# Longer warming, a second buffer for the halves of h, and a new order of small work in a fused gated block

**Profiler page.** The page is one execution under the profiler, slowest core; times in us unless marked ns, Lnnn a source line. Parts: engine busy times, 40 slices in busy tenths (PEclk is TensorE's granted clock), DMA queues, the critical chain, the costliest instruction groups (busy, mean ns, idle before and its releaser), DMA issues.

```text
span 306.7 us, 5303 instructions
## 1 busy us (share of the span) xinstructions
PE 290.6 (95%) x1422; PEld 141.3 (46%) x1437; DVE 255.6 (83%) x422; ACT 225.2 (73%) x311; POOL 234.6 (76%) x258
## 2 busy tenths in 40 slices
PE   1889999999999999999999999999999999999994
PEld 1445555544544545444334444444444444444453
DVE  5679977879979885799989899998898889887972
ACT  6949687767968756777997797777866886776650
POOL 3454863789888868957678799999889887977862
PEclk9979999999999999999999999999999999999998
DMA  7796787988886997213153635865444433543142
GB/s 251 245 316 208 293 292 275 385 249 260 229 189 138 246 261 315 88 60 87 37 100 71 118 74 120 126 150 98 110 114 109 88 73 79 120 86 87 52 103 106
DMA packets 58886, 49.10 MB, mean 160 GB/s; under 512 B 51119, under 2 KB 51119, under 8 KB 56560
## 3 DMA queue, kind: packets, MB, share of 16 engines
q1 hardware_dynamic: 54304, 35.43, 45.0%
q0 software_dynamic: 4560, 13.40, 12.8%
HBM read 28.35 MB, written 10.00 MB: 125 GB/s over the span
## 4 chain that ended last, share of the span: by engine, by line
PE 79%; DVE 7%; DMA 6%; issue 3%; ACT 2%; POOL 1%; DVEq 0%; ACTq 0%; POOLq 0%
PE banks L627 24%; PE banks L717 17%; PE banks L708 17%; PE banks L729 17%; DMA tern<-h_sb 5%; PE banks L634 2%; PE banks L602 1%; DMA xg<-in_x,gather_at 1%; PE banks L748 1%; DVE bn L1119 1%; POOL w_both L484 1%; DVE h_sb L1134 1%; DVE gu_sb L1138 1%; ACT turned L873 1%; DMA tok<-in_itok_BxS 1%
## 5 line engine op out<-in xcount | busy, mean ns | idle before, releaser
L627 PE MATMUL banks<-w_both,turned 128*128 x348 | 81.5, 383 | 1.4 <-ACT turned L873 0.8
L484 POOL TENSOR_TENSOR w_both<-raw 128x1024 f32<-128x1024 f32 (+1 forms) x32 | 75.0, 2343 | 6.7 <-DVE raw L1236 5.6
L953 ACT ACTIVATE w_both<-w_both,magic,raw 128x1024 f32 (+1 forms) x31 | 38.3, 1234 | 30.9 <-DVE raw L1253 30.9
L717 PE MATMUL banks<-tern,raw 128*128 128x512 bf16 x255 | 60.3, 379 | 0.7 <-DVE raw L1228 0.7
L708 PE MATMUL banks<-tern,raw 128*128 128x512 bf16 x251 | 59.9, 379 | 0.7 <-DVE raw L1236 0.4
L729 PE MATMUL banks<-tern,xg 128*128 128x512 bf16 x232 | 55.6, 379 | 0.5
L627 PEld LDWEIGHTS banks<-w_both,turned 128*128 128x128 f16 x348 | 34.3, 99 | 39.4 <-issue 5.3
L1228 DVE SCALAR_TENSOR_TENSOR raw<-banks,raw 128x1024 f32<-128x1024 f32 x32 | 41.0, 1280 | 8.0 <-issue 7.2
L1236 DVE SCALAR_TENSOR_TENSOR raw<-banks,raw 128x1024 f32<-128x1024 f32 x32 | 40.9, 1277 | 3.7 <-PE banks L717 3.7
L1243 DVE TENSOR_REDUCE raw<-w_both 128x1 f32<-128x1024 f32 (+1 forms) x32 | 38.8, 1211 | 4.0 <-POOL w_both L484 3.6
L717 PEld LDWEIGHTS banks<-tern,raw 128*128 (+1 forms) x256 | 24.9, 98 | 31.3 <-DVE raw L1228 1.6
(11 more groups left out here) (139 smaller groups left out, 412.5 us busy)
## 6 DMA issues: line engine op xcount, KB each, us to landing
raw<-in_ctx SPq DMA_DIRECT2D x4, 1024.0 KB, 6.8
raw<-in_L_ffn_gate_w SPq DMA_DIRECT2D x4, 1024.0 KB, 6.0
raw<-in_L_ffn_val_w SPq DMA_DIRECT2D x4, 1024.0 KB, 6.5
raw<-in_L_ffn_out_w SPq DMA_DIRECT2D x4, 1024.0 KB, 5.9
raw<-x_low SPq DMA_DIRECT2D x8, 257.5 KB, 3.8
raw<-x_high SPq DMA_DIRECT2D x8, 257.5 KB, 3.3
raw<-in_L_ffn_gate_b SPq DMA_DIRECT2D x1, 1024.0 KB, 8.2
raw<-in_L_ffn_val_b SPq DMA_DIRECT2D x1, 1024.0 KB, 9.6
```

What stands on the lines that cost most here:

```text
L484: nc.gpsimd.tensor_tensor(z[:, t % 2, 2 * D * c:2 * D * c + width], g_sb[:, c, 0:width], v_sb[:, c, 0:width], ALU.mult).then_inc(z_made, 1)
L627: last = nc.tensor.matmul(acc[:, :], a[:, k * P:(k + 1) * P], flat(w[:, bass.ds(e4 + k, 1), :]), start=(k == 0 and i == 0), stop=(k == KD ...
L717: last = nc.tensor.matmul(ring[pair][:, b, :], flat(xiT[:, bass.ds(t % 2, 1), k, :]), tern[:, G + k * HC + 2 * c + b, :], start=(k == 0), ...
L953: nc.scalar.activation(zq[:, a:b], flat(z[:, bass.ds(t % 2, 1), a:b]), ACT.Identity, scale=flat(sc[:, bass.ds(t, 1), 12:13]), bias=magic[: ...
```

**Starting point.**

| quantity | before |
|---|---|
| median of 3 runs | 308.0 us (307.81 to 308.88) |
| profiled execution: its own time / its span | 308.44 us / 306.7 us |
| PE (TensorE matmul) busy | 290.6 us, 95% |
| DVE (VectorE) busy | 255.6 us, 83% |
| ACT (ScalarE) busy | 225.2 us, 73% |
| POOL (GpSimd) busy | 234.6 us, 76% |
| mean granted clock of TensorE | 0.991 |

**Reference program.**

```python
def _layernorm(x, axis=-1, eps=1e-05):
    m = jnp.mean(x, axis=axis, keepdims=True)
    v = jnp.var(x, axis=axis, keepdims=True)
    return (x - m) / jnp.sqrt(v + eps)

def _L0_xattn_ref(hidden_states, token_ids, Wg, Wu, Wd):   # all three are ctx_2048, (4, 512, 512)
    expert_ids = jnp.minimum(tid // tokens_per_expert, E - 1)
    for e in range(E):
        g = jax.nn.silu(jnp.einsum('bsd,fd->bsf', hidden_states, Wg[e]))
        u = jnp.einsum('bsd,fd->bsf', hidden_states, Wu[e])
        y = jnp.einsum('bsf,df->bsd', g * u, Wd[e])
        out = jnp.where((expert_ids == e)[..., None], y, out)

def bit_linear(x, w, b):
    gamma_x = jnp.clip(jnp.max(jnp.abs(x), axis=-1, keepdims=True), 1e-05, None)
    scale_x = 127.0 / gamma_x
    x_dq = jnp.clip(jnp.round(x * scale_x), -128.0, 127.0) / scale_x
    gamma_w = jnp.clip(jnp.mean(jnp.abs(w)), 1e-05, None)
    w_dq = jnp.clip(jnp.round(w / gamma_w), -1.0, 1.0) * gamma_w
    return jnp.einsum('bsd,hd->bsh', x_dq, w_dq) + b
...
x = x + jnp.tanh(g_xattn[0]) * _L0_xattn_ref(_layernorm(x), itok, ctx, ctx, ctx)
gate = jax.nn.silu(bit_linear(h, gate_w, gate_b))          # h = _layernorm(x)
val = bit_linear(h, val_w, val_b)
x = x + jnp.tanh(g_ffn[0]) * bit_linear(gate * val, out_w, out_b)
```

**Patch.** It has five parts. `WARM` grows from 20 to 30. GpSimd waits for all of its eight constants before it copies `ident16`, and no longer after. VectorE runs `padding_before` (the places of the rows) ahead of the first two low weight parts. The units 9 to 16 use two buffers for the halves of h in turn, each with a semaphore of its own; the absolute sums of slot 7 come ahead of `h_hi(9)`. In the feed-forward tiles 1 and 2 VectorE evicts (`pre_val(t, 1)`) before it takes the maximum `z_max(t, 0)`, and in tile 2 the three small steps on x come after both.

```diff
--- before.py
+++ after.py
@@ -39,7 +39,7 @@
     SIGNED = (0, 0, 0, 0, 0, 0, 0, 1, 3, 5, 7, 8, 9, 10, 12, 14, 16, 17, 18)
     EARLY_SLOT = 15
     H_DMA = range(9, 17)
-    WARM = 20
+    WARM = 30
     HOT = (0, 8, COLS)
     COPIED = (1, 2, 4, 3, 5, 6)
     PIECES = E * KD // 2
@@ -68,9 +68,12 @@
                       for i in range(2))
         xg = sb("xg", [P, XG, D], f32)
         h_sb = sb("h_sb", [P, D], f32)
-        h16 = h_sb[:, :].bitcast(f16)
+        h16 = tern[:, 2 * G + 14:2 * G + 16, :].rearrange("p g d -> p (g d)").bitcast(f16), h_sb[:, :].bitcast(f16)
 
         h_next = tern[:, 2 * G + 12:2 * G + 14, :].rearrange("p g d -> p (g d)").bitcast(f32)
+
+        def h16_of(j):
+            return h16[(j - H_DMA[0]) % 2]
 
         def h_of(j):
             return h_next if isinstance(j, int) and j == H_DMA[-1] + 1 else h_sb[:, :]
@@ -217,7 +220,7 @@
         unit_bn, unit_aggr, x1_bn, x1_stats, eps_added, tile_rstds = (
             sem("unit_bn"), sem("unit_aggr"), sem("x1_bn"), sem("x1_stats"), sem("eps_added"), sem("tile_rstds"))
         wlo_pool, w_scaled, w_copied = sem("wlo_pool"), sem("w_scaled"), sem("w_copied")
-        h_turned, hTlo_half = sem("h_turned"), sem("hTlo_half")
+        h_turned, hTlo_half = [sem(f"h_turned{n}") for n in range(2)], sem("hTlo_half")
         h_half, hT_half, hThi_half = sem("h_half"), sem("hT_half"), sem("hThi_half")
         h_made, hT_done, hThi_made, hTlo_made = sem("h_made"), sem("hT_done"), sem("hThi_made"), sem("hTlo_made")
         a_done, silu_made, gu_made = sem("a_done"), sem("silu_made"), sem("gu_made")
@@ -241,6 +244,12 @@
         o_done, o_made, biased, stored = sem("o_done"), sem("o_made"), sem("biased"), [sem(f"stored{n}") for n in range(YS)]
         o_last = sem("o_last")
 
+        def h_turn_of(j):
+            return h_turned[(j - H_DMA[0]) % 2], 16
+
+        def h_turned_to(j):
+            return h_turned[(j - H_DMA[0]) % 2], 16 * ((j - H_DMA[0]) // 2 + 1)
+
         block = ctx.enter_context(nc.Block(no_gpsimd_drain=True))
 
         def flat(ap):
@@ -269,7 +278,7 @@
                 sp.wait_ge(hTlo_made, j + 1)
                 if j >= H_DMA[0] + 2:
                     sp.wait_ge(a_done, j - 1)
-                sp.dma_start_transpose(hT_dma[:, j % 2, :, :].rearrange("p i (k m) -> p (i k) m", m=P), h16).then_inc(h_turned, 16)
+                sp.dma_start_transpose(hT_dma[:, j % 2, :, :].rearrange("p i (k m) -> p (i k) m", m=P), h16_of(j)).then_inc(*h_turn_of(j))
 
             def load_weights(n):
                 m, q = n // 4, n % 4
@@ -378,6 +387,7 @@
             pool.wait_ge(consts32, 2)
             nc.gpsimd.tensor_scalar(iota_raised, iota_unit, CEIL, None, ALU.add).then_inc(units_raised, 1)
             pool.wait_ge(consts_made, 3)
+            pool.wait_ge(consts32, 8)
             nc.gpsimd.tensor_copy(ident16[:, :], ident32[:, :]).then_inc(consts16, 1)
 
             def gather(j):
@@ -484,7 +494,6 @@
                 nc.gpsimd.tensor_tensor(z[:, t % 2, 2 * D * c:2 * D * c + width], g_sb[:, c, 0:width],
                                         v_sb[:, c, 0:width], ALU.mult).then_inc(z_made, 1)
 
-            pool.wait_ge(consts32, 8)
             pool.wait_ge(gather_ready, 1)
             for j in range(3):
                 gather(j)
@@ -654,7 +663,7 @@
                         pe.wait_ge(wlo_made, 3)
                     low_made = (hTlo_made, j + 1)
                     if isinstance(j, int) and j in H_DMA:
-                        low_made = (h_turned, 16 * (j - H_DMA[0] + 1))
+                        low_made = h_turned_to(j)
                         pe.wait_ge(*low_made)
                     elif isinstance(j, int) and j == 0:
                         pe.wait_ge(hThi_half, 1)
@@ -849,11 +858,11 @@
             def h_hi(j):
                 if j in H_DMA:
                     act.wait_ge(h_made, j + 1)
-                    if j == H_DMA[0]:
-                        act.wait_ge(hT_done, j)
-                    else:
-                        act.wait_ge(h_turned, 16 * (j - H_DMA[0]))
-                    nc.scalar.activation(h16[:, 0:D], hT_ps[:, :], ACT.Copy, scale=H_SCALE).then_inc(hThi_made, 1)
+                    if j == H_DMA[0] + 1:
+                        act.wait_ge(hT_done, H_DMA[0])
+                    elif j > H_DMA[0] + 1:
+                        act.wait_ge(*h_turned_to(j - 2))
+                    nc.scalar.activation(h16_of(j)[:, 0:D], hT_ps[:, :], ACT.Copy, scale=H_SCALE).then_inc(hThi_made, 1)
                     return
                 if j == 0:
                     for half, done, made in ((0, hT_half, hThi_half), (1, hT_done, hThi_made)):
@@ -910,6 +919,11 @@
                 silu(j)
                 if 0 < j < UNITS - 1 and j + 1 not in H_DMA:
                     h_hi(j + 1)
+                late_sums = sums[j > 1:]
+                if j + 2 == H_DMA[0]:
+                    for p in late_sums:
+                        sum_abs(p)
+                    late_sums = ()
                 if j + 2 in H_DMA:
                     h_hi(j + 2)
                 if j == 0:
@@ -919,7 +933,7 @@
                     w_high(7)
                     w_copy(5)
                     w_scale(7)
-                for p in sums[j > 1:]:
+                for p in late_sums:
                     sum_abs(p)
                 if j >= EARLY_SLOT + 2:
                     x_round(j - EARLY_SLOT - 2)
@@ -1103,7 +1117,8 @@
                 elif j == H_DMA[-1] + 1:
                     dve.wait_ge(abs_summed, PAIRS)
                 elif j == H_DMA[-1] + 2:
-                    dve.wait_ge(h_turned, 16 * len(H_DMA))
+                    for j_last in H_DMA[-2:]:
+                        dve.wait_ge(*h_turned_to(j_last))
                 if j == 0:
                     for a, made in ((0, h_half), (D // 2, h_made)):
                         v.tensor_scalar(h_of(0)[:, a:a + D // 2], unit_rows(0)[:, a:a + D // 2], mean_var[:, n, 0:1], rstd[:, n:n + 1],
@@ -1130,7 +1145,7 @@
                         v.scalar_tensor_tensor(lo, first_hT[half], H_SCALE, hi, ALU.mult, ALU.subtract).then_inc(made, 1)
                     return
                 dve.wait_ge(hThi_made, j + 1)
-                hi, lo = (h16[:, 0:D], h16[:, D:2 * D]) if j in H_DMA else hT_of(j)
+                hi, lo = (h16_of(j)[:, 0:D], h16_of(j)[:, D:2 * D]) if j in H_DMA else hT_of(j)
                 v.scalar_tensor_tensor(lo, hT_ps[:, :], H_SCALE, hi, ALU.mult, ALU.subtract).then_inc(hTlo_made, 1)
 
             def gu(j):
@@ -1185,10 +1200,10 @@
                 v.scalar_tensor_tensor(scatter_at[:, 1, :], place_of, -float(EARLY * P), absent,
                                        ALU.add, ALU.add).then_inc(high_ready, 1)
 
+            padding_before()
             w_low(0)
             w_low(1)
             unit_stats(0)
-            padding_before()
             norm(0)
             unit_stats(1)
             h_low(0)
@@ -1325,20 +1340,26 @@
                     z_max(t - 1, 1)
                 if t >= 1:
                     z_max_both(t - 1)
-                if 2 <= t < TILES - 2:
+                if 3 <= t < TILES - 2:
                     x_max(t + 2)
                 if t >= 1:
                     z_scales(t - 1)
-                if 2 <= t < TILES - 2:
+                if 3 <= t < TILES - 2:
                     x_gamma(t + 2)
                 pre_gate(t, 1)
                 if t == 3:
                     finish(0)
-                if 2 <= t < TILES - 2:
+                if 3 <= t < TILES - 2:
                     x_scales(t + 2)
-                if 1 <= t < TILES - 1:
+                if 3 <= t < TILES - 1:
                     z_max(t, 0)
                 pre_val(t, 1)
+                if 1 <= t < 3:
+                    z_max(t, 0)
+                if t == 2:
+                    x_max(4)
+                    x_gamma(4)
+                    x_scales(4)
                 if t == 0:
                     x_max(3)
                     z_max(t, 0)
```

**Outcome.** New time over old: 0.9954, so close to no change.

The changed kernel takes 307.06 us (median of 20 executions, 304.97 to 311.96) against 308.57 us for the kernel before measured beside it (median of 20). The ratio, which leaves out executions over 1.5% longer than the shortest of the same kernel, is 0.9954, with a 95% interval of 0.9936 to 0.9971: 1.4 us faster (0.9 to 2.0 us). Measured once more beside the experiments it was 0.9957 (0.9927 to 0.9987). The forecast was 304.5 us, about 3.5 us faster, with 303.3 to 306.3 us as the range and a chance of 0.87 for more than 0.5%; the measured time lies above that range, and the gain is 0.46%.

A forecast was written before the change was run, and what follows sets the result against it. TensorE, busy 95% of the span, was taken to bound the kernel behind the first microseconds. Gains of 1.4 + 0.2 + 0.9 + 1.2 = 3.7 us, less 0.2 us for new small waits, gave 304.5 us, range 303.3 to 306.3 us.

The forecast's parts named there:

- the longer warming: Opening: ten more warming products fill TensorE's pause to about 16.5 us and keep full clock, saving 1.4 of 1.7 us.
- the other terms: Rest of the sum: 0.2 us for the places, 0.9 us for units 9 to 16, 1.2 us for tiles 1 and 2.
- new waits: Whole kernel: small waits expected to arise with the change, 0.2 us taken off the summed gain.
- the pause and the slow stretch: Opening: TensorE idle from near 14.4 to 16.2 us, then granted clock 0.71 over 17.2 to 23.0 us, losing 1.7 us.
- its case for no gain: Clock still drops, early units await last expert's weights, gaps of units 9 to 16 reappear: 308.0 us; within 0.5%: 0.11.
- The constants and places: Opening: constants awaited sooner give 0; places made before the first low parts remove ScalarE's 0.80 us wait, worth 0.2 us.
- the constants were long ready: Opening: the constants awaited sooner were ready long before, so moving the wait gains 0.
- The two buffers: Units 9 to 16: a second buffer removes the delay reaching TensorE as 0.33 and 0.54 us, worth 0.9 us.
- The first step: Units 9 to 16: ScalarE waited 2.02 us for the transposing DMA before it could overwrite the one buffer.
- Tiles 1 and 2: Eviction before the maximum removes gate products' waits of 0.42 and 0.66 us; with pipeline refill, 1.2 us.
- refilling TensorE's pipeline: Tiles 1 and 2: the refill after each stop, counted within the 1.2 us.

**Why the prediction was wrong in its size.**

**The main cause: the longer warming, forecast to save 1.4 us, saves nothing.** With 30 warming products and nothing else the kernel took 1.0015 times the time before (0.9989 to 1.0041), that is 0.5 us more, between 0.3 us less and 1.3 us more. Four profiles show why, by the time from the start to the first transposes of unit 0's gated product, in kernels whose opening differs in nothing but the warming. With 20 products it was 25.0 and 25.2 us where the clock fell after the pause, and 23.4 us in an execution where it did not; with 30 products and a late rise of the clock it was 24.3 us. So the longer warming gives back 0.7 to 0.9 us in the first case and costs 0.9 us in the second. The rest of the change did about what was forecast: the sum of the other terms was 2.3 us, less 0.2 us for new waits, and the measured effects alone are 1.2 us (two buffers), 1.0 us (tiles) and 0.6 us (constants and places, an interval that reaches 0), 2.8 us together. With the 0.5 us that the warming costs, that is 2.3 us; the whole change measured 1.4 us (0.9 to 2.0). The difference is within the errors of four separate measurements.

**The step that failed was to take the pause and the slow stretch of one profile for a fixed property of the kernel.** The prediction read a granted clock of 0.71 from 17.2 to 23.0 us and counted 1.7 us of loss, of which it put 1.4 us into its sum, as if every execution had it. Two things were wrong with it.

*The stretch is rare.* When the clock rises differs between executions. In eight profiles it rose between 11.05 and 14.06 us, though warming began at 8.5 us in all. Twenty products end by 14.4 us after an early rise, and by about 15.5 us after a late one; then the pause before the transposes shrinks from 1.8 to 0.7 us. Both profiles of a kernel with 20 products and a rise by 11.5 us had the slow stretch; the three with a rise between 12.7 and 13.6 us had none. The stretch takes about 0.0055 off the mean granted clock of an execution (an estimate: 1.7 us of 306.7 us), and the two profiles with it have 0.991 and 0.992. Of the 56 executions of the kernel before that were timed beside the experiments, 50 have 0.997 or more. So there was nothing to save in most executions. Nor does the longer warming rule out a low mean clock: 7 of 32 executions of the changed kernel still have 0.988 to 0.994, and they are its longest (308.7 to 312.0 us, the others 305.0 to 307.8 us); where in them the clock was low was not profiled.

The Trainium skill, page "TensorE: Matmul & The Clock Gate", section "What's actually happening", states that the hardware's activity window is "free-running" and "doesn't reset when your kernel starts", so that the point of the transition depends on where in it the first matmul lands. The spread of the rise over eight profiles is in line with that, though no run here isolates the mechanism. The page puts the variation at ±500 ns; here the measured spread is 3.0 us, and the measurement decides.

*The overrun is common.* The prediction priced ten more products at the pace of the last ones (0.22 us) and had warming end at 16.5 us. That is right only after an early rise: with a rise at 11.48 us the changed kernel ended its warming at 16.6 us and transposed from 16.45 us on. After a late rise (both other profiles with 30 products) more of the thirty run at half the pace, 0.43 us apart. With a rise at 14.06 us the transposes waited until 17.77 us, though both halves of h were ready at 15.97 us: 1.8 us of TensorE's path spent on products that nobody reads.

**The start of unit 0 was not all that held the opening.** With 20 products in the changed kernel the products of unit 0 began at 16.95 us, 1.8 us sooner than in the changed kernel's profile (18.71 us), but the first transposes of unit 0's gated product only 1.0 us sooner (23.56 against 24.55 us), because ScalarE waited 1.24 us for the last expert's weights. That kernel's median is 0.45 us below the changed one's, with overlapping intervals (0.9927, 0.9892 to 0.9962, against 0.9957, 0.9927 to 0.9987). The prediction had this wait as part of its case for no gain; it is real where unit 0 starts early.

**The constants and places were undersized, 0 + 0.2 us.** Alone they measured 0.6 us, with an interval that reaches 0 (0.9954 to 1.0005). The step from "the constants were long ready" to "0" looks wrong: with both edits the first gather is issued at 9.24 us instead of 9.88 us and the products of unit 0 start at 17.16 us instead of 17.59 us. GpSimd's wait for the gather's addresses ends at 8.94 us in both kernels; with the wait for the constants directly ahead of it the gather follows 0.9 us later, and without it 0.3 us later. The moved wait is therefore the likely cause, but the two edits were not run apart.

**The two buffers, forecast 0.9 us, measured 1.2 us (0.7 to 1.6).** The sum took 0.33 and 0.54 us as stops of TensorE. The 0.54 us is idle time of the weight loads alone, which overlap the products; TensorE's own row at that place has no wait:

```profile
95.33 0.65 PE L634 MATMUL banks<-ident,gu_sb 128*128 128x128 f32 x4
```

So that the size came out near is in part luck. The first step was seen rightly, ScalarE's waits of up to 2 us for the transposing DMA go, but not what follows. In the changed kernel VectorE then waits 1.34 and 1.05 us for gathers, and TensorE 1.26 us behind the first. From the transposes of unit 7's gated product to those of unit 18's the profiles with one buffer took 65.3, 65.1, 65.5 and 67.9 us, those with two 65.5, 65.9, 65.2 and 65.2 us. The gain and the loss stand in different units: from unit 10 to unit 18 it is 46.1 to 46.8 us with two buffers and 46.5 to 48.4 us with one, from unit 7 to unit 10 it is 18.4 to 19.7 us with two and 17.9 to 19.5 us with one. So the ordinary case hardly moves in the profiles and what is missing is the long one; the times agree in kind: the kernel with the buffers alone ranged from 306.7 to 307.6 us, the kernel before beside it from 306.9 to 310.3 us. That the gain lies in the long cases is read from eight profiles and not tested.

**Tiles 1 and 2, forecast 1.2 us, measured 1.0 us (0.4 to 1.5).** The eviction first removes the wait of 0.42 us and halves that of 0.66 us, where the forecast had both go; the wait in tile 5 grows from 0.22 or 0.23 us to about 0.3 us. The profiles give the size more sharply than the times: from the transposes of unit 18's gated product to the end of the span the four kernels with the old order took 175.8 to 175.9 us and the four with the new one 175.1 to 175.2 us. That is 0.7 us, so the term was 0.5 us too large; the 0.1 us in it for refilling TensorE's pipeline is not seen in any run by itself.

**What to carry to other kernels.**

Before a term of a sum rests on a clock dip or on a pause beside it, look whether other executions have it: here the mean granted clock of each execution showed that 50 of 56 did not. Filler work whose length depends on when the clock rises belongs only where its longest case still ends before the real input is ready; here 20 products did (they ended by 15.5 us, and the transposes followed 0.5 to 0.7 us later) and 30 did not (17.9 us, with the input ready at 16.0 us). When a wait for one DMA is removed, look which transfer the next in-order list waits for: here VectorE's waits for gathers took back in units 8 to 10 a part of what the second buffer gave behind them.

**What the runs showed of the hardware.**

The rise of TensorE's clock, from 1.2 to 2.4 GHz by the spacing of the same products (0.43 to 0.22 us), came between 11.05 and 14.06 us in eight profiles, with matmuls under way from 8.5 us in all of them and small ones from 3.6 us on. The granted clock listed by the profile is 1.00 also ahead of the rise, where the spacing is 0.43 us. In the two profiles with a low stretch in the opening (granted clock 0.71 over 17.2 to 23.0 us), TensorE had stood idle for 1.8 and 2.0 us just before the transposes; with pauses of 0.5 to 0.7 us there, or none, it kept the full clock. Both low stretches followed a rise by 11.5 us; the one other profile with such a rise had no pause and no low stretch.
